# adaLN block with MoE: gate applied in the eviction, output in halves, epsilon on VectorE, modulation first, MLP weights rounded by GpSimd

**Profiler page.** How to read it: one execution, slowest core, us unless ns; L and a number is a source line. 1 busy time by engine, 2 the same in 40 slices (tenths; PEclk the granted TensorE clock), 3 DMA queues, 4 the chain that set the end, 5 groups by cost and what they waited for, 6 DMA issues and landing times.

```text
span 399.2 us, 4565 instructions
## 1 busy us (share of the span) xinstructions
PE 374.7 (94%) x1594; PEld 288.2 (72%) x1594; DVE 249.6 (63%) x429; ACT 209.3 (52%) x326; POOL 103.4 (26%) x87
## 2 busy tenths in 40 slices
...
DMA packets 18662, 34.80 MB, mean 87 GB/s; under 512 B 2480, under 2 KB 5936, under 8 KB 18640
## 3 DMA queue, kind: packets, MB, share of 16 engines
...
## 4 chain that ended last, share of the span: by engine, by line
PE 75%; DVE 11%; ACT 8%; issue 3%; DMA 1%; POOL 0%; SPq 0%; DVEq 0%; ACTq 0%
PE ps L1302 10%; PE ps L1304 10%; PE ps L1303 10%; PE ps L1326 5%; PE ps L1330 5%; PE ps L1327 5%; PE ps L1063 4%; PE ps L1064 4%; PE ps L1080 3%; PE ps L1253 3%; PE ps L1258 3%; PE ps L1254 3%; DVE w L1013 2%; ACT L444 2%; DVE w L1017 1%
## 5 line engine op out<-in xcount | busy, mean ns | idle before, releaser
L364 POOL TENSOR_TENSOR wsm_lo<-w,wsm_hi 128x768 fp32r<-128x768 f32 (+1 forms) x40 | 70.4, 1762 | 250.0 <-ACT wsm_hi L668 234.6
L1302 PE MATMUL ps<-b_hi,wsm_hi 128*128 128x512 f32 x200 | 79.3, 396 | 0.1
L1304 PE MATMUL ps<-b_lo,wsm_hi 128*128 128x512 f32 x200 | 78.9, 395 | 0.0
L1303 PE MATMUL ps<-b_hi,wsm_lo 128*128 128x512 f32 x200 | 78.9, 394 | 0.0
L680 ACT ACTIVATE a_hi<-w 128x512 fp32r<-128x512 f32 x50 | 31.6, 632 | 84.3 <-DVE w L1017 84.2
L1013 DVE TENSOR_TENSOR w<-w,gate_b 128x512 f32<-128x512 f32 x44 | 42.5, 965 | 40.0 <-ACT w L674 40.0
L1022 DVE TENSOR_TENSOR a_lo<-w,a_hi 128x512 fp32r<-128x512 f32 x50 | 34.9, 700 | 31.4 <-ACT a_hi L680 31.4
L674 ACT ACTIVATE w<-ps 128x512 f32<-128x512 f32 x50 | 29.8, 596 | 34.9 <-PE ps L1304 34.8
L1302 PEld LDWEIGHTS ps<-b_hi,wsm_hi 128*128 128x128 f32 x200 | 37.7, 188 | 9.4 <-DVE w L1017 0.7
L1304 PEld LDWEIGHTS ps<-b_lo,wsm_hi 128*128 128x128 f32 x200 | 37.7, 188 | 8.8
L1303 PEld LDWEIGHTS ps<-b_hi,wsm_lo 128*128 128x128 f32 x200 | 37.7, 188 | 8.6
...
## 6 DMA issues: line engine op xcount, KB each, us to landing
...
```

What stands on the lines that cost most here:

```text
L364: return nc.gpsimd.tensor_tensor(lo, raw, f32(hi), ALU.subtract)
L1302: mm(bank, mgu(wsm_hi, slot, k, which), b_hi[b][:, k, :], start=k == 0, stop=False)
L1303: mm(bank, mgu(wsm_lo, slot, k, which), b_hi[b][:, k, :], start=False, stop=False)
L1304: last = mm(bank, mgu(wsm_hi, slot, k, which), b_lo[b][:, k, :], start=False, stop=k == KC - 1)
```

**Starting point.**

| | before |
|---|---|
| median of 3 runs | 401.03 us (400.9 to 401.55) |
| the profiled execution | 401.27 us |
| its span, first to last instruction | 399.2 us |
| TensorE busy | 374.7 us (94%) |
| VectorE busy | 249.6 us (63%) |
| ScalarE busy | 209.3 us (52%) |
| GpSimd busy | 103.4 us (26%) |
| mean granted TensorE clock | 0.986 |

**Computes.**

```python
mod = (silu(c) @ wmod).reshape(2, 6, 1, 256)
sa, ca, ga, sb, cb, gb = (mod[:, i] for i in range(6))
ga = (2 * (ga >= 0) - 1) * maximum(abs(ga), 0.25)      # gb the same
h = layernorm(x) * (1 + ca) + sa
x = x + ga * attn(h)
h = layernorm(x) * (1 + cb) + sb
x = x + gb * moe(h)           # 16 experts of width 176, top 4, and a shared one of 352

# attn(h): h1 = LN(h); xc = silu(conv4(h1)); q, k, v = h1 @ Wq, Wk, Wv by heads of 16
q, k = q * rsqrt(sum(q*q) + 1e-12), k * rsqrt(sum(k*k) + 1e-12);  v = LN(v)
u = sigmoid(xc @ Wig) * k * v
mem_t = gamma_t * mem_{t-1} + u_t                      # gamma = sigmoid(xc @ Wg)
out = LN(mem) * q
og = (out - mean(out)) * rsqrt(var(out) + 1e-5)        # per head
h = h + ((og * gnw + gnb) * sigmoid(xc @ Wog)) @ Wo
return h + (silu(LN(h) @ Wgate) * (LN(h) @ Wval)) @ Wout
```

**Modification.**

1. **Start.** PE's list begins with warm.3, then shift, gate and chan, and t1 of b=0 after them. SP issues `wmod` 1 and 2 ahead of `wsm` 0. ACT's list begins with shift.0 and has gate.0 between the rstd steps; `wsm` roundings come later.
2. **The MoE gate.** gb is no longer made broadcast (PE `gate` makes ga alone) but with channels on the partitions, in `chan` (24 records instead of 16). DVE copies it to `gbc` in `modc` and floors it in a new step `gbc`. `sum_out` multiplies by it as the scale of its eviction. `finish` is one addition, straight from PSUM.
3. **The end in halves.** The last down product finishes one channel tile after the other; the eviction waits for each; the transposes signal after the first two token tiles and after the last two; `finish` and the output DMA work on halves of 256 tokens.
4. **Epsilon.** `vo` is one product with `blk`. A new step `sqe` on DVE (two operations for each b) computes q² x 16 EPS + o² ahead of it. `blk_eps` is gone.
5. **MLP weights.** The six rounding copies move from ACT (`chunk`, which leaves SCALAR_PLAN) to GpSimd (`chunkhi`, a tensor_copy of 128 x 1024).
6. **All four lists** are reordered; apart from the steps named they hold the same steps.

```diff
 TENSOR_PLAN = """
-    shift.0 shift.1 t1.0.0 warm.3 gate.0 t1.0.1 gate.1 chan q.0 k.0 v.0 ig.0 ssk.0 ssv.0 ga.0 t1.1.2 u.0 og.0 mem.0 q.1
-    oc.0 vo.0 k.1 wo.0 v.1 tw.0 ig.1 t2.0 ssk.1 ga.1 up.0.0 ssv.1 up.0.1 og.1 u.1 down.0.0 up.0.2 mem.1 up.0.3 down.0.1
-    oc.1 vo.1 up.0.4 down.0.2 wo.1 down.0.3 tw.1 up.0.5 up.0.6 up.0.7 t2.1 down.0.4 down.0.5 up.1.0 up.1.1 down.0.6
-    down.0.7 up.1.2 down.1.0 tm.0 up.1.3 down.1.1 up.1.4 down.1.2 up.1.5 up.1.6 t3.0 down.1.3 up.1.7 logits.0 down.1.4
-    down.1.5 wt.0 down.1.6 eup.0.0 eup.0.1 down.1.7 edown.0.0 tm.1 eup.0.2 eup.0.3 edown.0.1 edown.0.2 eup.0.4 eup.0.5
-    t3.1 edown.0.3 eup.0.6 logits.1 edown.0.4 eup.0.7 edown.0.5 edown.0.6 wt.1
+    warm.3 shift.0 shift.1 gate.0 gate.1 chan t1.0.0 t1.0.1 q.0 k.0 v.0 ig.0 ssk.0 ssv.0 ga.0 t1.1.2 u.0 og.0 mem.0 q.1
+    oc.0 k.1 vo.0 v.1 wo.0 ig.1 tw.0 ga.1 ssk.1 t2.0 ssv.1 og.1 up.0.0 u.1 up.0.1 mem.1 down.0.0 up.0.2 oc.1 up.0.3
+    vo.1 down.0.1 up.0.4 wo.1 down.0.2 tw.1 up.0.5 down.0.3 up.0.6 down.0.4 down.0.5 t2.1 up.0.7 down.0.6 up.1.0
+    down.0.7 up.1.1 tm.0 up.1.2 down.1.0 up.1.3 down.1.1 up.1.4 t3.0 down.1.2 up.1.5 logits.0 down.1.3 down.1.4 up.1.6
+    wt.0 up.1.7 eup.0.0 eup.0.1 eup.0.2 down.1.5 edown.0.0 down.1.6 down.1.7 eup.0.3 tm.1 edown.0.1 eup.0.4 edown.0.2
+    eup.0.5 t3.1 edown.0.3 eup.0.6 edown.0.4 logits.1 eup.0.7 edown.0.5 wt.1 edown.0.6
...
 SCALAR_PLAN = """
-    rstd.0.0.0 shift.0 rstd.0.0.1 wsm.0 wsm.1 rstd.0.1.0 shift.1 wsm.2 rstd.0.1.1 wsm.3 gate.0 h1.0 chunk.0 gate.1
-    wsm.4 chunk.1 q.0 wsm.5 xconv.0 sqk.0 sqv.0 chunk.2 ig.0 rk.0 rv.0 ga.0 h1.1 sqm.0 og.0 rm.0 chunk.3 q.1 wsm.6
-    sqo.0 ro.0 gated.0 k.1 chunk.4 wo.0 v.1 xconv.1 ig.1 h2.0 rk.1 silu.0.0 ga.1 rv.1 hid.0.0 silu.0.1 hid.0.1 og.1
+    shift.0 rstd.0.0.0 rstd.0.0.1 gate.0 rstd.0.1.0 rstd.0.1.1 wsm.0 wsm.1 h1.0 gate.1 shift.1 wsm.2 wsm.3 q.0 wsm.4
+    xconv.0 sqv.0 sqk.0 ig.0 rk.0 rv.0 wsm.5 ga.0 h1.1 sqm.0 og.0 rm.0 wsm.6 q.1 sqo.0 k.1 ro.0 v.1 gated.0 xconv.1
+    wo.0 ig.1 ga.1 rk.1 h2.0 rv.1 silu.0.0 og.1 silu.0.1 sqm.1 hid.0.0 rm.1 hid.0.1 silu.0.2 sqo.1 silu.0.3 hid.0.2
...
 VECTOR_PLAN = """
-    var0.0.0 var0.0.1 scaled0.0.0 shifted.0.0 var1.0.0 scaled0.0.1 hn1.0.0 shifted.0.1 vsum var1.0.1 var0.1.2 hn1.0.1
-    scaled0.1.2 h1lo.0.0 scaled h1lo.0.1 conv.0.0 modc conv.0.1 xlo.0.0 xlo.0.1 shifted.1.2 a1.0 var1.1.2 uk.0 hn1.1.2
-    uv.0 gamma.0 mem.0 h1lo.1.0 modg.0 osig.0 h1lo.1.1 o1.0 conv.1.0 gated.0 outlo.0 conv.1.1 wo.0 var2.0 xlo.1.0
-    xlo.1.1 hn2.0 a1.1 h2lo.0 prod.0.0 gamma.1 uk.1 uv.1 prod.0.1 hidlo.0.0 mem.1 prod.0.2 hidlo.0.1 osig.1 o1.1
+    var0.0.0 var0.0.1 scaled0.0.0 scaled0.0.1 scaled shifted.0.0 shifted.0.1 var1.0.0 var1.0.1 hn1.0.0 hn1.0.1 modc
+    h1lo.0.0 vsum h1lo.0.1 conv.0.0 conv.0.1 xlo.0.0 var0.1.2 xlo.0.1 scaled0.1.2 shifted.1.2 var1.1.2 a1.0 uk.0
+    hn1.1.2 uv.0 gamma.0 mem.0 h1lo.1.0 conv.1.0 h1lo.1.1 o1.0 osig.0 sqe.0 conv.1.1 gated.0 outlo.0 xlo.1.0 xlo.1.1
+    wo.0 var2.0 a1.1 hn2.0 uk.1 h2lo.0 gamma.1 uv.1 prod.0.0 mem.1 modg.0 prod.0.1 hidlo.0.0 o1.1 hidlo.0.1 prod.0.2
...
 POOL_PLAN = """
-    vcentre wsm.0 rstd.1.0 wsm.1 chunk.0 wsm.2 wsm.3 chunk.1 wsm.4 wsm.5 chunk.2 sqq.0 rstd.1.1 wsm.6 chunk.3 sqq.1
-    sqk.1 chunk.4 sqv.1 rstd.0.2 elow.0 chunk.5 rstd.1.2 elow.1 elow.2 rstd.0.3 elow.3 elow.4 elow.5 rstd.1.3 elow.6
-    elow.7
+    wsm.0 wsm.1 vcentre wsm.2 wsm.3 chunkhi.0 chunk.0 wsm.4 rstd.1.0 rstd.1.1 wsm.5 chunkhi.1 chunk.1 chunkhi.2 sqq.0
+    chunk.2 chunkhi.3 chunkhi.4 wsm.6 chunk.3 chunk.4 sqv.1 sqk.1 sqq.1 chunkhi.5 rstd.0.2 rstd.1.2 chunk.5 elow.0
+    elow.1 elow.2 rstd.0.3 elow.3 elow.4 elow.5 rstd.1.3 elow.6 elow.7
...
             sp.dma_start(par_sb[:, :], par).then_inc(s("par_in"), 16)
+            load_wmod(1)
+            load_wmod(2)
             load_wsm(0)
             load_x(1, x_in[2])
             load_wsm(1)
-            load_wmod(1)
-            load_wmod(2)
...
+                for h in range(2):
+                    sp.wait_ge(s("y_ready"), 2 * b + h + 1)
+                    r = b * T + h * 2 * P
+                    sp.dma_start(out[r:r + 2 * P, :].rearrange("(t p) c -> p t c", p=P),
+                                 hm[b][:, 2 * h:2 * h + 2, :]).then_inc(s("out_done"), 16)
...
+            def chunk_high(c):
+
+                pool.wait_ge(stage_in[c % 2], 16 * (c // 2 + 1))
+                raw, hi, _ = chunk(c)
+                nc.gpsimd.tensor_copy(hi, raw).then_inc(s("chunk_hi_pool"), 1)
...
             def gate(b):
                 act.wait_ge(s("mod_gate"), b + 1)
-                nc.scalar.activation(mod[:, b, 2:4, :], CV[:, b, :].rearrange("p (j c) -> p j c", c=C),
-                                     ACT.Copy).then_inc(s("mod_gate_sb"), 1)
+                nc.scalar.activation(mod[:, b, 2, :], CV[:, b, 0:C], ACT.Copy).then_inc(s("mod_gate_sb"), 1)
...
             def sum_out(b):
-                act.wait_ge(s(f"mdown{b}"), NM)
-                for c in range(KC):
-                    nc.scalar.activation(W[b][0][:, c, :], PS[2 * b][:, c, :], ACT.Copy).then_inc(s("msum_sb"), 1)
+                act.wait_ge(s("gbc_ready"), 1)
+                for c in range(KC):
+                    act.wait_ge(s("msum_psum"), KC * b + c + 1)
+                    nc.scalar.activation(W[b][0][:, c, :], PS[2 * b][:, c, :], ACT.Copy,
+                                         scale=gbc[:, c, b:b + 1]).then_inc(s("msum_sb"), 1)
...
+            def sqe(b):
+
+                for c in range(KC):
+                    dve.wait_ge(s("sqq_ready"), KC * b + c + 1)
+                    dve.wait_ge(s("sqo_ready"), KC * b + c + 1)
+                    nc.vector.scalar_tensor_tensor(W[b][6][:, c, :], W[b][4][:, c, :], EPS * HD, W[b][6][:, c, :],
+                                                   ALU.mult, ALU.add).then_inc(s("sqe_ready"), 1)
...
             def finish(b):
-                dve.wait_ge(s("mt_psum"), b + 1)
-                link(nc.vector.tensor_tensor(tok(W[b][2]), tok(PS[2 * b + 1]), per_token(b, 3), ALU.mult))
-                nc.vector.tensor_tensor(hm[b][:, :, :], hm[b][:, :, :], tok(W[b][2]), ALU.add).then_inc(s("y_ready"), 1)
+                for h in range(2):
+                    dve.wait_ge(s("mt_psum"), 2 * b + h + 1)
+                    t = slice(2 * h, 2 * h + 2)
+                    nc.vector.tensor_tensor(hm[b][:, t, :], hm[b][:, t, :], tok(PS[2 * b + 1])[:, t, :],
+                                            ALU.add).then_inc(s("y_ready"), 1)
...
             def vo(b):
-                pe.wait_ge(s("blk_eps_ready"), 1)
-                for c in range(KC):
-                    pe.wait_ge(s("sqq_ready"), KC * b + c + 1)
+                for c in range(KC):
                     pe.wait_ge(s("o1_ready"), KC * b + c + 1)
-                    mm(PB(b)[:, c, :], blk_eps[:, :], W[b][4][:, c, :], start=True, stop=False)
-                    pe.wait_ge(s("sqo_ready"), KC * b + c + 1)
-                    mm(PB(b)[:, c, :], blk, W[b][6][:, c, :], start=False, stop=True).then_inc(s("vo_psum"), 1)
+                    pe.wait_ge(s("sqe_ready"), KC * b + c + 1)
+                    mm(PB(b)[:, c, :], blk, W[b][6][:, c, :], start=True, stop=True).then_inc(s("vo_psum"), 1)
...
+                if i == NM - 1:
+                    for m in range(KC):
+                        out_ = PS[2 * b][:, m, :]
+                        mm(out_, mdn(wsm_hi, slot, m), a_hi[b][:, j, :], start=False, stop=False)
+                        mm(out_, mdn(wsm_lo, slot, m), a_hi[b][:, j, :], start=False, stop=False)
+                        if m == 0:
+                            pe.wait_ge(s(f"mlo{b}"), i + 1)
+                        last = mm(out_, mdn(wsm_hi, slot, m), a_lo[b][:, j, :], start=False, stop=True)
+                        last.then_inc(s("msum_psum"), 1)
+                    return
```

106 lines of the change are left out of this document (58 added, 48 removed).

**Outcome.** Faster: a run takes 1.3% less time than it did.

The kernel after takes 396.59 us (median of 6 runs, 395.75 to 397.04), beside 401.38 us of the kernel before on the same chip (6 runs): ratio 0.9873, 95% interval 0.9853 to 0.9893. That is 4.8 us less by the medians (5.1 by the ratio, interval 4.3 to 5.9) where 9.8 were forecast, and the 396.6 us of rival 1. The profiled execution took 395.83 us, with a span of 394.1 against 399.2.

A forecast was written before the change was run, and what follows sets the result against it. PE, busy 94% of the span, was taken as the bound, hanging last on the chain to ig.1. Start to t2.0 5.8, b=1's epsilon 1.7 and tail 2.3 summed to 9.8 us gained: median 391.2 us, range 388.0 to 397.5.

The forecast's parts named there:

- rival 1: Head start used up in DVE: 3.3 us held before a1.0, t2.0 waits 2.1 longer; 4.4 left, 396.6 us, chance 0.20.
- The start: Up to h1.0: warm.3 first and earlier gates let h1.0 start 4.9 us earlier; not all of it arrives at ig.1.
- the tail: After the last matmul: evictions, additions and output in halves gain 2.3 us, bounds 1.9 to 3.0.
- What bounds: PE, busy 94%; ig.1 at 74.17 us is the last point where it hangs on a chain, queued work behind.
- From mem.0 to ig.1: 11.2 us kept from mem.0 to oc.0's end; sqe.0's wait covered by k.1; wo.0 at 64.5, ig.1 near 67.5.
- taken above as 1 to 2 us: Price of GpSimd's rounding in DVE's waits, as GpSimd is busy beside hn1.1.2 and gamma; mem.0's scan near 45.
- The wait at t2.0: New PE wait of 1.6 us: 4.5 us of work between tw.0 and t2.0 against a chain of some 6.
- together 5.8: Gain from start through ig.1: 7.4 less a new wait of 1.6, shorter gates and b=0's epsilon contained.
- Epsilon: Four matmuls (3.44 us) leave PE: 1.72 us gained for b=1; b=0's wait covered by k.1, counted in the 5.8.
- The rest, counted as 0: Other moves after 78 us, such as wt.0, chunk.5 and t3.1: 0 gained, within 1.5 us each way.
- rival 2: More comes through, with no collisions and GpSimd copies of 1.0 us: another 2.7, 388.5 us, chance 0.15.
- Rivals 3 and 4: Rival 3: GpSimd bounds 36 to 75 us, 405.8, chance 0.05; rival 4: start as long as before, 401, chance 0.02.

The follow-up runs named there:

- e7: Kernel after with its start undone (modulation loads and each engine's steps up to q.0 in the old order): 400.24 us, ratio 0.9976 to before.
- e3: Kernel after with GpSimd's low parts of chunks 3 and 4 behind b=1's squares, chunkhi.5 behind rstd.0.2: 394.05 us, ratio 0.9822 to before.
- e8: Kernel after with the six MLP weight roundings back on ScalarE, GpSimd keeping only the low parts: 392.70 us, ratio 0.9801 to before.
- e9: Kernel after with ScalarE rounding (chunks 3, 4 behind o's squares), og.1 ahead of t2.0, chunk 5's low part ahead of rstd.1.2: 390.42 us, ratio 0.9736.
- e4: Kernel after with the epsilon matmuls back on PE and sqe gone from VectorE: 398.09 us, ratio 0.9931 to before.
- e1: Kernel before with only the MoE gate in the eviction and the output in halves: 398.96 us, ratio 0.9948 to before.
- e5: Kernel after with og.1 ahead of t2.0, chunks 3, 4 low parts behind b=1's squares, chunk 5's ahead of rstd.1.2: 393.24 us, ratio 0.9821.

**Why the prediction was half right.**

The measured time lies inside the range of 388.0 to 397.5, but the forecast was 391.2, and about half of the 9.8 us came. The start, b=1's epsilon and the tail came as forecast; the stage between mem.0 and the MLP did not.

**What bounds: right in kind, short in one link.** The chain before ig.1 was taken as the last point at which PE hangs. Once it is shorter, tw.0, sum, var2, rstd, hn2, t2.0 is the next. From the start of tw.0 to the end of hn2.0 it took 7.0 us before (70.69 to 77.69) and 7.6 after (72.96 to 80.59). Before, PE came to t2.0 0.75 us behind that end, still at work on ig.1; after, it stood there 2.16 us. The 0.6 us more are in GpSimd's two small rstd operations (0.23 and 1.04 us before, 0.57 and 1.32 after). The last of them and hn2.0, before and after:

```profile
75.23 1.04 POOL L410 TENSOR_TENSOR rr<-rr,const 128x4 f32<-128x4 f32 x1
76.30 1.39 DVE L737 TENSOR_SCALAR w<-hm,mv,rr 128x256 f32<-128x256 f32 x4 [0.30 <-POOL rr L410]
...
77.85 1.32 POOL L423 TENSOR_TENSOR rr<-rr,const 128x4 f32<-128x4 f32 x1
79.21 1.38 DVE L753 TENSOR_SCALAR w<-hm,mv,rr 128x256 f32<-128x256 f32 x4 [0.93 <-POOL rr L423]
```

**The start: right.** h1.0 at 17.26 (forecast 16.8), shifted 1.67 us (1.8), a1.0 at 35.76 (36), mem.0 at 45.71 (45). The gain reaches the end (e7: 4.1 us). GpSimd did stand at rstd.1.1.

**From mem.0 to ig.1: the step that failed, "behind sqe on DVE stand conv.1.1 and gated.0, and that waits for ro.0 anyway".** oc.0 was in time, but sqe.0 was priced at two operations of 0.69, up to 0.97, and took 4.55 us beside three GpSimd instructions of 1.71, 2.84 and 2.84. gated.0 did not wait for ro.0, which was out at 61.80: VectorE reached it only at 63.64. Its first half came level with ScalarE's second copy of v.1 (65.2 and 65.3), its second half made ScalarE wait 0.86 us, and ig.1 hangs on that. wo.0 started at 65.96 (forecast 64.5) and ig.1 at 69.96 (67.5): 2.5 us. With less of GpSimd beside sqe.0, ig.1 comes 1.9 (e3), 1.8 (e8) and 2.5 us (e9) earlier. The price "taken above as 1 to 2 us" for part five was booked on gamma alone, where it was about right (2.75 us in place of 0.68). Part five costs 2.9 us in this kernel (e8) and earns nothing that the runs show, though the copy took 1.04 us and not the 1.5 of the prediction.

**The wait at t2.0: right in place, too small.** 2.16 us against 1.6, because the chain behind tw.0's end, 6.0 us before and so read rightly as "some 6", became 6.6; the low clock, which the prediction saw leave ig.1 and counted as 1.6 gained, came back behind t2.0: 0.17 of 10 us, 1.7 us. So the "together 5.8" was 2.5 + 0.6 + 1.7 too high up to here, which leaves 1.0 by this sum and 0.6 by the trace.

**Epsilon: 1.7 for b=1 forecast, b=0's share inside the 5.8; 2.3 measured for both (e4).** b=1 about as said, 1.5 in the trace; b=0's share is what sqe.0 lost.

**The tail: right.** 2.3 in the trace, 2.1 in e1.

**The rest, counted as 0.** Gone are the 0.6 us waits before u.1 and wt.0, and the largest of the earlier trace rows, 1.6 us at t3.1, is 0.3. It had the cause that decides this case, and the prediction did not see it: VectorE's hn3.1 in the kernel before, beside a GpSimd subtraction of 1.81 us:

```profile
195.38 2.92 DVE L737 TENSOR_SCALAR w<-hm,mv,rr 128x256 f32<-128x256 f32 x4
```

After, it takes 1.39. New are 0.3 us for chunk 5 behind rstd.1.2 ("just in time" was too late), 0.7 close behind, where hn2.1 took 4.98 us beside chunk 5's low part and the next subtraction (1.39 in e5, where that low part comes earlier), and 0.4 for a low part in the MoE; the first two are gone in e9. Together 1.2 us gained, within the 1.5 allowed. The trace then adds up to 0.6 + 1.7 + 1.2 + 2.3, less 0.4 of a new wait in the last down product: 5.4 against 5.1 by the spans, 0.3 of it open.

**The rivals.** The time is rival 1's to 0.1 us, and that is luck. Its kind of cause is right: GpSimd holds VectorE, for 3.2 us at sqe.0, and t2.0 does wait. Its terms are not: nothing was held before a1.0 where it put 3.3 us, and t2.0 waited 0.6 longer where it put 2.1. Of rival 2 the copies of 1.0 came, the absence of collisions did not. By the rule of the Trainium skill's GPSIMD Engine Reference (Key points) on the shared interfaces, which the prediction weighed, sqe with its two SBUF inputs is among the exposed operations. The runs agree: sqe.0's pair took 4.55 us in the kernel after, and 0.68 and 0.69 in e9. So the price belonged in the sum where sqe's neighbours on GpSimd would be, and not once for all. Rivals 3 and 4 did not occur.
